# Attention and routed experts on eight cores: weight halves stored one after the other, routing tables built a tile later, and another order of the first expert loads

**Profiler page.** How to read it: one execution, slowest core, us unless ns; L and a number is a source line. 1 busy time by engine, 2 the same in 40 slices (tenths; PEclk the granted TensorE clock), 3 DMA queues, 4 the chain that set the end, 5 groups by cost and what they waited for, 6 DMA issues and landing times.

```text
span 1203.8 us, 17077 instructions; the slowest of 8 cores (1174.3 to 1203.8 us)
## 1 busy us (share of the span) xinstructions
PE 943.0 (78%) x6009; PEld 535.8 (45%) x6009; DVE 487.9 (41%) x1096; ACT 341.0 (28%) x534; POOL 293.7 (24%) x284
## 2 busy tenths in 40 slices
PE   1589978969879751899469999997999899999300
PEld 0254335436355320464144454554667566675100
DVE  4267495877977743112103232121112111221286
ACT  4043234345353230321101312211213122220066
POOL 1000030260453427313021020210211211010383
PEclk9879977978978875899779999998989899999755
DMA  9981015005002090978969599596666757100687
GB/s 165 203 207 71 1 71 172 4 1 174 3 10 97 1 175 27 156 148 165 183 111 171 135 159 210 89 191 132 135 142 127 166 123 140 45 10 28 210 259 246
DMA packets 38259, 146.31 MB, mean 122 GB/s; under 512 B 11424, under 2 KB 15648, under 8 KB 33184
## 3 DMA queue, kind: packets, MB, share of 16 engines
q0 software_dynamic: 24064, 98.74, 43.7%
q1 hardware_dynamic: 14112, 46.49, 11.0%
HBM read 432.62 MB, written 23.07 MB: 379 GB/s over the span
## 4 chain that ended last, share of the span: by engine, by line
PE 58%; DMA 13%; DVE 12%; issue 8%; POOL 5%; another core or an unknown queue 1%; ACT 1%; DVEq 1%; ACTq 0%; POOLq 0%; SPq 0%
PE U L476 21%; PE U L461 20%; PE U L250 7%; DMA W<-wx,WIDX 6%; PE U L398 5%; DVE W L517 3%; PE U L264 3%; DMA W<-wx 2%; DMA W<-wv 2%; POOL W L1410 2%; DVE W L525 2%; PE U L438 1%; PE U L286 1%; DMA W<-y,PI 1%
## 5 line engine op out<-in xcount | busy, mean ns | idle before, releaser
L476 PE MATMUL U<-W,F 128*128 128x512 bf16 x1280 | 287.9, 383 | 39.2 <-DMA W<-wx,WIDX 36.1
L461 PE MATMUL U<-F,W 128*128 128x128 bf16 (+2 forms) x2560 | 291.1, 276 | 8.8 <-issue 7.7
L250 PE MATMUL U<-F,W 128*128 128x512 bf16 x896 | 212.8, 401 | 52.2 <-DMA W<-wk 24.8
L461 PEld LDWEIGHTS U<-F,W 128*128 128x128 bf16 x2560 | 213.1, 100 | 87.6 <-issue 13.2
L476 PEld LDWEIGHTS U<-W,F 128*128 128x128 bf16 x1280 | 124.5, 99 | 186.9 <-issue 48.5
L1228 ACT ACTIVATE F<-U 128x512 bf16<-128x512 f32 x160 | 95.4, 597 | 374.9 <-PE U L461 345.2
L1314 POOL DMA_INDIRECT W<-wx,WIDX x80 | 79.4, 993 | 490.6 <-PE U L476 239.7
L1033 DVE TENSOR_TENSOR F<-F 128x512 bf16<-128x512 bf16 x160 | 68.2, 427 | 246.0 <-ACT F L1228 244.7
L250 PEld LDWEIGHTS U<-F,W 128*128 128x128 bf16 x896 | 91.1, 103 | 171.4 <-issue 80.2
L1040 DVE CAST F<-U 128x1024 bf16<-128x1024 f32 x40 | 49.0, 1225 | 269.2 <-PE U L476 250.7
L1291 POOL TENSOR_TENSOR W<-W,F 128x1024 f32<-128x1024 f32 x16 | 41.3, 2607 | 245.9 <-DMA W<-xr 245.8
(11 more groups left out here) (212 smaller groups left out, 667.2 us busy)
## 6 DMA issues: line engine op xcount, KB each, us to landing
W<-wx POOLq DMA_DIRECT2D x8, 2048.0 KB
y<-F SPq DMA_DIRECT2D x40, 256.0 KB
F<-xt SPq DMA_DIRECT2D x4, 2052.0 KB, 11.2
W<-xr SPq DMA_DIRECT2D x16, 512.0 KB, 8.8
out<-W SPq DMA_DIRECT2D x16, 512.0 KB
W<-wo SPq DMA_DIRECT2D x1, 4096.0 KB, 47.4
x<-W SPq DMA_DIRECT2D x16, 256.0 KB, 10.1
F<-x POOLq DMA_DIRECT2D x1, 4096.0 KB, 15.8
```

The costliest lines, as they stand in the source:

```text
L250: ins = T_.matmul(P[bank], w[:, kc, mc * 128:(mc + 1) * 128], x[:, kc, :], start=(kc == 0), stop=(kc == KC - 1))
L461: ins = T_.matmul(P[q % 3][:, i * cols:(i + 1) * cols], w[:, k, (hb % 8) * 128:(hb % 8 + 1) * 128], XTT[g % 2][:, k, off:off + cols], star ...
L476: ins = T_.matmul(P[4 + 2 * (blk % 2) + half], HT[:, k, off:off + 128], w[:, k, :], start=(k == 0), stop=(k == HC - 1))
```

**Starting point.**

| what | value |
| --- | --- |
| time, median of 3 (lowest, highest) | 1205.29 us (1204.39, 1208.9) |
| profiled execution: its time, its span | 1205.31 us, 1203.8 us on core 7 |
| spans of the eight cores | 1174.3 to 1203.8 us |
| TensorE busy (share of the span) | 943.0 us (78%) |
| VectorE, ScalarE, GpSimd busy | 487.9, 341.0, 293.7 us |
| mean granted TensorE clock of core 7 | 0.877 |
| queue of GpSimd's transfers | 98.74 MB, 43.7% of 16 engines' span |
| stretch 582 to 612 us: TensorE busy, granted clock, DMA share, rate | 2.63 us, 0.59, 0.90, 176 GB/s |

**Computes.**

```python
# one RWKV-like attention, two layer norms, eight experts with top-2 routing
xk, xv, xr = (x * m + shifted(x) * (1 - m) for m in (time_mix_k, time_mix_v, time_mix_r))
k, v, r = xk @ Wk.T, xv @ Wv.T, xr @ Wr.T
state = k * v + exp(time_decay) * state              # scan over time
out = r * (time_first * k * v + state)
x = layernorm(x + (layernorm(out) * ln_g + ln_b) @ Wo.T)
scores = sigmoid(x @ gate_w.T)
top_scores, sel = top_k(scores + expert_bias, 2)
for e in range(8):                                   # up: 1024 -> 2048, down: 2048 -> 1024
    w_t = sum(where(sel == e, top_scores, 0))
    acc += square(relu((x * w_t) @ w_up[e].T)) @ w_down[e].T
x = layernorm(x + acc)
```

**Patch.**

- The key and value weights lie in memory, and in their slots, as two halves one after the other; a half is a contiguous 4096 numbers of each partition and not eight pieces of 512.
- Tiles 1 and 2: places and token numbers are worked out after the logits of the next tile and not in its sixth step; hots 4 to 7 and the small products that build the table go into the projections of the tile after it. Tile 3 stays where it was. For tile 4, hots 4 to 7 are made by VectorE in a place of their own, and TensorE takes those first.
- In tiles 1 to 3, mixes of the next tile begin in the seventh step and not in the fifth; four of eight move behind the projections. ScalarE's scalings begin two steps later.
- Set two has no fixed first load of expert two; its first indirect loads move the weights themselves. The third fixed quarter of set one is issued before the last hots. The order of loads in groups 0 and 3 is another.
- The first five row blocks are transposed into five PSUM banks instead of one; VectorE copies two of them, ScalarE three.

```diff
@@
         SLOT = [W8[:, i * SL:(i + 1) * SL].bitcast(BF16) for i in range(NSLOT)]
-        WKT, WVT, WRT, WOT = [w.rearrange("p (k m) -> p k m", k=KC) for w in SLOT[0:4]]
+        WRT, WOT = [w.rearrange("p (k m) -> p k m", k=KC) for w in SLOT[2:4]]
+        WKT, WVT = [[w[:, 4096 * i:4096 * i + 4096].rearrange("p (k m) -> p k m", k=KC) for i in range(2)]
+                    for w in SLOT[0:2]]
         O = W8[:, 4 * SL:4 * SL + 8192].bitcast(BF16).rearrange("p (k t) -> p k t", k=KC)
...
         TO_G, TO_B = [HOT[:, 256 + 256 * i:512 + 256 * i].bitcast(F32) for i in range(2)]
+        HOTL = W8[:, 7 * SL:7 * SL + 3072].bitcast(BF16)
         GATEB = HOT[:, 768:896]
@@
         def _(eng):
-            def project(bank, w, x, mc):
+            def project(bank, w, x, col):
                 for kc in range(KC):
-                    ins = T_.matmul(P[bank], w[:, kc, mc * 128:(mc + 1) * 128], x[:, kc, :],
+                    ins = T_.matmul(P[bank], w[:, kc, col * 128:(col + 1) * 128], x[:, kc, :],
                                     start=(kc == 0), stop=(kc == KC - 1))
@@
 
+                if t > 1 and t < LAST and some[0] == 0:
+                    eng.wait_ge(*at("v_tok", t - 1))
+                opens, closes = (4, 3) if t == LAST else (0, 7)
                 for h in some:
-                    eng.wait_ge(*at("g_hot", t, h))
+                    eng.wait_ge(*at("v_hot" if t == LAST and h >= 4 else "g_hot", t, h))
+                    table = HOTL if t == LAST and h >= 4 else HOT
                     for part in (1, 2):
-                        ins = T_.matmul(P[bank][:, first:first + 128], HOT[:, (h % 4) * 384:(h % 4) * 384 + 128],
-                                        HOT[:, (h % 4) * 384 + part * 128:(h % 4) * 384 + part * 128 + 128],
-                                        start=(h == 0 and part == 1), stop=(h == 7 and part == 2))
+                        ins = T_.matmul(P[bank][:, first:first + 128], table[:, (h % 4) * 384:(h % 4) * 384 + 128],
+                                        table[:, (h % 4) * 384 + part * 128:(h % 4) * 384 + part * 128 + 128],
+                                        start=(h == opens and part == 1), stop=(h == closes and part == 2))
                     ins.then_inc(*up("p_tok", t, h))
@@
                         eng.wait_ge(*at("v_xg", 2))
-                    project(mc % 2, WKT, MK[b], mc).then_inc(*up("p_k", t, mc))
+                    project(mc % 2, WKT[mc // 4], MK[b], mc % 4).then_inc(*up("p_k", t, mc))
                     if mc == 0:
@@
                         eng.wait_ge(*at("v_z", t - 1, 2))
-                    project(2 + mc % 2, WVT, MV[b], mc).then_inc(*up("p_v", t, mc))
+                    project(2 + mc % 2, WVT[mc // 4], MV[b], mc % 4).then_inc(*up("p_v", t, mc))
                     if t > 0:
@@
                         rank(t - 1)
+                    if t > 2 and mc == 1:
+                        eng.wait_ge(*at("v_xg", t))
+                        tokens(t - 2, 6, 128, range(4))
+                    if t > 2 and mc == 3:
+                        tokens(t - 2, 6, 128, range(4, 8))
 
@@
                 stats(t)
-                if t > 1:
-                    eng.wait_ge(*at("v_xg", t))
+                if t == LAST:
                     tokens(t - 1, 6, 128, range(4))
                 out_proj(t)
-                if t > 1:
+                if t == LAST:
                     tokens(t - 1, 6, 128, range(4, 8))
@@
             eng.wait_ge(*at("v_z", LAST, 3))
-            tokens(LAST, 4, 0, range(8))
+            tokens(LAST, 4, 0, (4, 5, 6, 7, 0, 1, 2, 3))
             eng.wait_ge(*at("v_tab", "hot"))
@@
                 eng.wait_ge(gsem[blk % RING], 16 * (blk // RING + 1))
-                if blk >= 1:
+                if blk >= GBLK:
                     eng.wait_ge(*at("a_xt", blk - 1))
+                bank = 3 + blk if blk < GBLK else 3
                 for k in range(KC):
-                    ins = T_.transpose(PB[3][:, k * 128:(k + 1) * 128],
+                    ins = T_.transpose(PB[bank][:, k * 128:(k + 1) * 128],
                                        XG[:, blk % RING, k * 128:(k + 1) * 128], IDB)
...
                 s = OFGROUP[n] % 2
-                eng.wait_ge(wsem[4 * s + quarter], 16 * (TURN[n] + 2))
+                eng.wait_ge(wsem[4 * s + quarter], 16 * (TURN[n] + 2 - s))
                 return SLOT[4 * s + quarter]
...
                 each = 4 // WIDTH[n]
-                eng.wait_ge(*at("a_xt", FIRST[n + 1] - 1))
+                eng.wait_ge(*at("a_xt", FIRST[n + 1] - 1 if n > 0 else 2))
+                if n == 0:
+                    eng.wait_ge(*at("v_xt", 3))
                 for piece in range(PIECES[n]):
@@
                 i = mc % 2
-                lead = 6 if t == 0 else 4
+                lead = 6
                 ahead = range(2 * (mc - lead), 2 * (mc - lead) + 2) if mc >= lead and t + 1 < NT else []
@@
 
+            def hots(h):
+
+                off = (h % 4) * 384
+                V.tensor_scalar(HOTL[:, off:off + 128], IOTA, RQ[:, 8 + h:9 + h], None, ALU.is_equal)
+                V.tensor_scalar(HOTL[:, off + 128:off + 256], IOTA, RQ[:, h:h + 1],
+                                128.0 * (4 * LAST - 4 + h % 4), ALU.is_equal, ALU.mult)
+                V.tensor_scalar(HOTL[:, off + 256:off + 384], IOTA, RQ[:, h:h + 1], c("token", 0, 1),
+                                ALU.is_equal, ALU.mult).then_inc(*up("v_hot", LAST, h))
+
             def table(t, bank, first):
 
-                eng.wait_ge(*at("p_tok", t, 7))
+                eng.wait_ge(*at("p_tok", t, 3 if t == LAST else 7))
                 if t == 1:
@@
                     part_masks = masks(t - 1)
+                if t == 2:
+                    x_gate(t)
                 for mc in range(KC):
@@
                         next(part_masks, None)
-                    if t > 1 and mc == 0:
+                    if t > 2 and mc == 0:
                         x_gate(t)
-                    if t > 2 and mc == 0:
+                    if t > 2 and mc == 5:
                         table(t - 2, 6, 128)
-                    if t > 1 and mc == 5:
+                    if t == LAST and mc == 5:
                         places(t - 1)
...
                     fold("wo")
+                mix(t + 1, range(4, 8)) if more else None
                 norm0(t)
@@
                 logits0(t)
+                if 1 < t < LAST:
+                    places(t - 1)
+                    tokens(t - 1)
                 mix(t + 1, range(13, 15)) if more else None
@@
             tokens(LAST)
+            eng.wait_ge(*at("v_rq", LAST, "rq"))
+            for h in range(4, 8):
+                hots(h)
 
@@
                 first = FRESH + s * (HALF + 1)
-                V.memset(LOADED[:, first:first + 1], 1.0 + s).then_inc(*up("v_tab", "first", s))
+                V.memset(LOADED[:, first:first + 1], 1.0 - s).then_inc(*up("v_tab", "first", s))
                 V.tensor_tensor_scan(LOADED[:, first + 1:first + 1 + HALF], RT[:, HALF * s:HALF * s + HALF],
-                                     LOADED[:, NOW + HALF * s:NOW + HALF * s + HALF], 1.0 + s,
+                                     LOADED[:, NOW + HALF * s:NOW + HALF * s + HALF], 1.0 - s,
                                      ALU.mult, ALU.add).then_inc(*up("v_tab", "held", s))
@@
 
+            for blk in (1, 3):
+                eng.wait_ge(*at("p_xt", blk))
+                V.tensor_copy(XTT[0][:, :, blk * 128:(blk + 1) * 128],
+                              PB[3 + blk].rearrange("p (k t) -> p k t", k=KC)).then_inc(*up("v_xt", blk))
             for n in range(NLIST + 1):
@@
                         sums(mc - 5)
-                    if more and mc >= 3:
-                        scale_x(t + 1, range(2 * mc - 6, 2 * mc - 4))
+                    if more and mc >= 5:
+                        scale_x(t + 1, range(2 * mc - 10, 2 * mc - 8))
                 o_square(t, KC - 1)
                 if t == 1:
+                    scale_x(2, range(6, 8))
                     eng.wait_ge(*at("p_fold", "bias"))
...
                     S.activation(CV, U[2][:, :], AF.Copy).then_inc(*up("a_cvec"))
-                scale_x(t + 1, range(10, 12)) if more else None
+                scale_x(t + 1, range(8 if t == 1 else 6, 12)) if more else None
                 eng.wait_ge(*at("v_st", t, "var"))
@@
                 S.activation(XTT[g % 2][:, :, (blk % GBLK) * 128:(blk % GBLK + 1) * 128],
-                             PB[3].rearrange("p (k t) -> p k t", k=KC), AF.Copy
+                             PB[3 + blk if blk < GBLK else 3].rearrange("p (k t) -> p k t", k=KC), AF.Copy
                              ).then_inc(*up("a_xt", blk))
 
-            for blk in range(GBLK):
+            for blk in (0, 2, 4):
                 rows_t(blk)
@@
 
-            def first_load(s, quarter):
-
-                q = 4 * s + quarter
-                row = 512 * s + 128 * quarter
-                G.dma_start(SLOT[q], wx_d[row:row + 128, :]).then_inc(wsem[q], 16)
```

(78 more changed lines are left out.)

**Estimate beforehand.** The prediction took TensorE to be waiting for something else in each of three stages. Gains of 27 + 7 + 5 + 3 + 8 + 5 = 55 us led to 1150 us, range 1133 to 1172.

**Effect.** Faster: a run takes 3.5% less time than it did.

| what | before | changed |
| --- | --- | --- |
| time, median | 1207.1 us | 1164.97 us |
| ratio | | 0.9653, 95% interval 0.9619 to 0.9687 |
| profiled execution: its time, its span | 1205.31 us, 1203.8 us on core 7 | 1163.0 us, 1161.5 us on core 2 |
| median span of cores 0 to 3, 4 to 7 | 1183.6, 1198.1 us | 1157.5, 1137.2 us |
| TensorE busy (share) | 943.0 us (78%) | 941.2 us (81%) |

The kernel is about 42 us faster, the work of TensorE is the same, and GpSimd's queue moves 98.73 MB, as before. Some executions of every kernel run several per cent longer with a lower granted clock on one die, and the ratios leave those out.

What follows compares the result with a forecast made beforehand.

Steps and rivals of the forecast that it cites:

- 27 us for this wait: Experts, first groups: TensorE's 27.4 us wait for unit 1's down weights should nearly vanish with the slow restart, gaining 27 us.
- a queue that ends close to the need: Experts, first groups: 2 us held back from the gain on unit 1's down weights wait.
- The later waits: Experts: the other two waits for down weights hold 8.7 us; the new order in group 3 should take 7 us.
- The gate and the tables: Between attention and experts: sharing hots takes four, 9 us, off GpSimd; counted as 5 us.
- the five banks: Before the first up product: transposes in five banks save about 3 us.
- the expert table on VectorE: Between attention and experts: this table then ends last, so only 5 of the 9 us taken off GpSimd count.
- Attention: Tiles 1 to 3: four mixes, 3.1 us, leave VectorE-limited steps and places leave two tiles; half counted, 8 us.
- this stretch had room: Attention, between tiles: the stretch is TensorE's and has room for the moved mixes; no separate size.
- The start: Start: TensorE waits 16.2 us for the second value half; longer pieces should bring it some 5 us sooner.

**Why the gain came, and why it was 13 us smaller than forecast.**

The main cause of the measured outcome is the new order of the first expert loads. With the old loads alone put back the kernel took 1185.38 us instead of 1164.97, which is half of the 42 us. Before, TensorE waited 23 to 29 us on every core for the down weights of unit 1, the second unit of the first expert. They need no bytes (their expert was already there) but stood in GpSimd's queue behind six real quarters. The forecast named this wait and this reason, and both are shown: the wait is gone from the changed kernel, and it comes back with the old loads (20 to 26 us).

Where it went wrong is the size: it counted 27 us for this wait and 7 for the later ones, 34 together, and the loads gave 20 to 23. The step that failed is that the time would vanish with the wait. The first stretch of the experts did get 24.6 us shorter on the slower die (first relu to block 4: 125.7 to 101.1 us), but the next blocks took 5.8 us longer (40.1 to 45.9) and the five after them 3.4 us (72.6 to 76.0). On the other die 26.0 us were won and 7.8 given back. TensorE now waits 3.9 to 7.9 us, by core, in the up product of unit 3, the second unit of the second expert, whose weights also need no bytes and also stand behind real quarters; the engines of the DMA are full there (share 1.01 from 554 to 580 us). The forecast kept 2 us for "a queue that ends close to the need"; it was 8 to 9. The Trainium skill says in "DMA: Bandwidth & Descriptors", section "Two DMAs through the same engine are not ordered", that descriptors within one queue of one engine start in order but are pipelined. By that rule a load that moves nothing starts no earlier than the transfers ahead of it in its queue, and the traces agree in three places (units 1, 3 and 9).

Whether another order could have saved the rest was tried with one quarter. With the second quarter of the third expert moved behind the up loads of unit 3, that unit's wait of 6.7 us (core 2) went, and 6.5 us came back one product later, at 636 us. From block 4 to 13 only 2.4 us were won on the slower die. That does not show that the bytes set a limit here: in that run the engines were nearly idle from 560 to 570 us (share 0.25), since GpSimd stood before a load that TensorE had to make room for, with the moved quarter behind it, and the load that TensorE then waited for stood behind a quarter of the fourth expert that was not needed for another 45 us. Each order tried made one product wait; how small the wait can get stays open.

The later waits, expected to give 7 us, gave 2.7 (block 18 to 24: 111.4 to 108.7 us; 5.0 on the other die, 105.5 to 100.5). The change puts a quarter of the sixth expert behind the down loads of unit 7, and so directly ahead of the up loads of unit 9: the wait of 8 to 12 us in a down product of before became 2 to 6 us in the up product of unit 9, with another restart at half the clock, 16.69 us for a product that takes 13.97. With that quarter behind unit 9's up loads, block 18 to 24 took 100.4 us, 8 less, and the kernel, with both moves, 1155.2 us.

The gate and the tables were forecast at 5 us, the five banks at 3. Measured, from the last scan to the indices it went from 61.7 to 52.9 us, 8.8 us, and from there to the first relu from 18.0 to 16.1. No run undid this part, so its cause is read from the waits alone: TensorE waited 19.3 us for hots of GpSimd before and 5.7 now. The forecast had taken 9 us for the four hots that leave GpSimd and kept back 4 of them for the expert table on VectorE; the 4 did not show.

Attention was forecast at 8 us for mixes and places together; the stages give 6 to 7, but not by the mixes, so that this term came near by luck. With the mixes alone put back the kernel took 1160.86 us, no slower. They shorten the scans of tiles 2 and 3 by 1.1 us each and not by 3.1, and they cost about 3 of the 5 us by which the stretch between tiles 1 and 2 grew: the copy of the bias vector waits 10.3 us for them there, and the output projection 4 to 5 us behind it. The forecast said that this stretch had room; for tile 1 it had not. What remains of the 9.5 us in tile 2 and 3.5 us in tile 3, with the mixes back still 8.4 and 2.3, goes with the work that left VectorE's steps there: places and token numbers, the gate's copy of tile 2 taken ahead of the masks (TensorE waited 4.5 us for it before). No run undid these, so that this is argued and not shown, and how it divides between them was not measured.

The start was forecast at 5 us. With the old pieces alone put back the kernel took 1171.05 us, 6 to 8 us more, and the end of tile 0 came at 78.7 us instead of 72.7. The reason given, shorter waits for the second value half, is right, though the price was not seen: the rows of x land later, and the first scan comes at 45 to 47 us instead of 34 to 36.

In sum, the terms were 34, 8, 8 and 5, and measured 20 to 23, 11, 6 and 6 to 8: three near enough, one of them by luck, and of the large one a third or more did not come. The time of 1165 us lies within the stated range of 1133 to 1172.

**What to carry to other kernels.**

- A wait for a transfer that moves nothing is a wait for everything ahead of it in its queue. Before a new order of loads is credited with the whole wait, list for each later load what stands ahead of it in the queue, also for those that move nothing, and look for a stop of the issuing engine that lets the queue run empty.
- Every wait of TensorE is priced with its restart: the first product behind it took about 2 to 3 us longer here, since it began at 1.2 GHz and not at 2.4 (granted clock 0.81 as the mean of the 10 us behind the wait of 6.7 us, 1.00 later).
- Work that is moved out of a busy stage has its own readers. Look for the one event behind it that others wait for (here the copy of a bias vector), not only at the idle time of the engine.

**What the runs showed of the hardware that was not expected.**

TensorE can stand still without waiting for anything that the profile shows. While GpSimd issued five row gathers in 6 us, TensorE on one die made 41 weight loads of a narrow up product (128 columns) in 6 us, where a core of the other die made 105 in the same place, then ran 6.8 us at half the clock; block 24 to 29 took 78.9 us instead of 71.9. It happened in both late bursts of gathers on all four cores of one die and on no core of the other. With those ten gathers left out (the blocks behind them then compute on old rows), block 24 to 29 took 71.9 us on all eight cores, and the kernel 1154.1 us instead of 1164.97. Whether it is their issue or their bytes was not separated. At earlier bursts, which that run kept, two of its cores lost 2.7 to 3.9 us each time. Before and in four of the variants the die was cores 4 to 7, in the changed kernel's own profile cores 0 to 3; what chooses the die stays open. Since one die has it before and after, it takes no part in the 42 us.

That the gaps are a lack of instructions is a guess. In the Trainium skill, "Runtime: NRT & Kernel Launch", section "Instruction fetch mechanics", an engine's instructions come in blocks of 16 KiB over a DMA queue of their own, at a cost that is mostly hidden. The traces agree with the blocks (packets of 16384 bytes on an instruction queue, about 1 us each), but in these bursts the fetching, if that is what the gaps are, was not hidden; the packets themselves were hardly slower there (0.96 and 1.24 us on core 2).
